# State-space convolution of 128 channels in split fp32r: a quarter of the input turned by 32x32 blocks on VectorE and through a DRAM scratch, with new orders on every engine

## What was changed

The last four blocks of 128 positions of each channel (512 of 2048) are no longer turned on TensorE. VectorE transposes them in blocks of 32x32 into `x_turned`; SyncE writes that to a DRAM scratch `blocks`, waits for it, and reads it back by four transfers into `x_blocks`, which puts the blocks where a full 128x128 transpose would; ScalarE and VectorE then split it into high and low parts, one step later than the other three groups. The low part of the readout matrix is made on GpSimd and not on VectorE. The first decay and rotation of the old chain is done by VectorE (one scaled sum and two half-height ones), and not by VectorE, ScalarE and GpSimd together. The order of the work within a step is new on GpSimd, ScalarE, VectorE and TensorE.

```diff

+PRO_GROUPS = 5
...
+        x_turned = sb("x_turned", [P, 4, 4, P // 4])
+        x_blocks = sb("x_blocks", [P, 2, 4, P])
...
+        blocks = nc.dram_tensor("blocks", [2, P, 4 * P], F32, kind="Internal")
...
+            def move_blocks(k, i):
+
+                eng.wait_ge(blocks_turned, k + 2)
+                eng.dma_start(blocks[i, :, :], x_turned[:, :, :, :].rearrange("p j c b -> p (j c b)")).then_inc(blocks_written, 16)
+                eng.wait_ge(blocks_written, k * 16 + 32)
+                rows = blocks[i, :, :].rearrange("(i t) (j n) -> j t i n", i=4, j=4)
+                for j in range(4):
+                    eng.dma_start(x_blocks[j * P // 4:(j + 1) * P // 4, i, :, :], rows[j]).then_inc(blocks_loaded[i], 16)
+
...
                     eng.dma_start(x_all[:, r, :], channel_of(x, k + 3)).then_inc(x_loaded[r], 16)
+                if exists(k, 2):
+                    move_blocks(k, u % 2)
                 if exists(k, 3):
-                    store_k(r, group_no(k, 4))
+                    store_k(r, group_no(k, MATRICES))
...
+                def readout_lo():
+                    if exists(k, 3):
+                        if first(k):
+                            eng.wait_ge(q_split, 2)
+                        eng.wait_ge(q_hi, k + 4)
+                        eng.tensor_tensor(Q[:, r3, 1, 0:NQ], Qf[:, r3 % 2, 0:NQ], Q[:, r3, 0, 0:NQ].bitcast(F32),
+                                          ALU.subtract).then_inc(q_split, 1)
+
...
                 readout_part(0)
-                tables(0)
                 readout_part(1)
-                old_sum(0)
                 readout_part(2)
                 new_lo(0)
+                old_lo(0)
                 readout_part(3)
+                tables(0)
                 new_sum(1)
-                old_lo(0)
                 old_sum(1)
-                tables(1)
                 if u == 0 and q is not None:
                     next_tables(q + 1)
+                powers_part(0)
+                readout_lo()
                 new_sum(2)
+                old_sum(2)
                 new_lo(1)
-                powers_part(0)
                 old_lo(1)
-                old_sum(2)
+                new_lo(2)
+                old_lo(2)
+                tables(1)
+                powers_part(1)
+                new_sum(3)
+                powers_part(2)
                 tables(2)
-                new_lo(2)
-                new_sum(3)
-                old_lo(2)
-                powers_part(1)
-                powers_part(2)
+                new_lo(3)
                 tables(3)
-                new_lo(3)
...
+                def blocks_high():
+                    if exists(k, 1) and not first(k):
+                        eng.wait_ge(blocks_loaded[(u + 1) % 2], (quad_of(q) * 2 + u // 2) * 64 + 64)
+                        eng.activation(U[(u + 1) % UNROLL][0][:, 12:16, :].rearrange("p c (i b) -> p i c b", i=4),
+                                       x_blocks[:, (u + 1) % 2, :, :].rearrange("p i (c b) -> p i c b", c=4),
+                                       ACT.Copy).then_inc(blocks_hi, 1)
 
...
+                tables(1)
                 input_hi(0)
                 input_hi(1)
                 new_state_hi(0)
+                old_state_hi(0)
                 new_rotation(1)
-                tables(1)
-                old_state_hi(0)
                 old_rotation(1)
                 readout_hi()
+                new_state_hi(1)
                 new_rotation(2)
-                new_state_hi(1)
+                old_rotation(2)
+                old_state_hi(1)
+                blocks_high()
+                new_state_hi(2)
+                old_state_hi(2)
+                input_hi(2)
+                new_rotation(3)
+                matrices_hi()
                 tables(2)
-                old_state_hi(1)
-                input_hi(2)
-                old_rotation(2)
-                new_state_hi(2)
-                new_rotation(3)
-                old_state_hi(2)
-                input_hi(3)
-                matrices_hi()
+                tables(3)
                 new_state_hi(3)
-                tables(3)
...
-                        src = place(d - 1, True) if d > 0 else place(3, False)
                         if d == 0:
                             eng.wait_ge(old_projected, k + 1)
                             eng.wait_ge(new_next, new_no(k - 1, 3) + 1)
                         else:
                             eng.wait_ge(old_next, old_no(k, d - 1) + 1)
-                        eng.scalar_tensor_tensor(Tr[:, place(d, True), :], SF[:, src, :], lam[:, u, 0:1], ps_old[:, P * d:P * (d + 1)],
+                        src = place(d - 1, True) if d > 0 else place(3, False)
+                        projected = ps_old[:, P * d:P * (d + 1)]
+                        eng.scalar_tensor_tensor(Tr[:, place(d, True), :] if d > 0 else projected, SF[:, src, :], lam[:, u, 0:1], projected,
                                                  ALU.mult, ALU.add).then_inc(old_scaled, 1)
+
+                def old_first():
+                    if has(k, 0, True):
+                        eng.wait_ge(old_scaled, old_no(k, 0) + 1)
+                        for half, other in ((slice(0, N), slice(N, P)), (slice(N, P), slice(0, N))):
+                            ins = eng.scalar_tensor_tensor(SF[half, place(0, True), :], SF[other, place(3, False), :], lam[other, u, 1:2],
+                                                           ps_old[half, 0:P], ALU.mult, ALU.add)
+                        ins.then_inc(old_next, 1)
 
...
+                def turn_blocks():
+                    if exists(k, 2):
+                        r = (u + 2) % UNROLL
+                        eng.wait_ge(x_loaded[r], 16 if first(k) else (quad_of(q) + (u >= 2)) * 16 + 16)
+                        if not first(k):
+                            eng.wait_ge(blocks_written, k * 16 + 16)
+                        eng.transpose(x_turned[:, :, :, :].rearrange("p j c b -> p c j b"),
+                                      x_all[:, r, L - 4 * P:L].rearrange("p (c j t) -> p c j t", c=4, j=4)).then_inc(blocks_turned, 1)
+
+                def blocks_lo():
+                    if exists(k, 1) and not first(k):
+                        hi, lo = (U[(u + 1) % UNROLL][i][:, 12:16, :].rearrange("p c (i b) -> p i c b", i=4) for i in range(2))
+                        eng.wait_ge(blocks_hi, k + 1)
+                        eng.tensor_tensor(lo, x_blocks[:, (u + 1) % 2, :, :].rearrange("p i (c b) -> p i c b", c=4),
+                                          hi.bitcast(F32), ALU.subtract).then_inc(blocks_split, 1)
 
...
                 next_decays(slice(0, UNROLL - 1))
+                old_scale(0)
                 first_state()
-                old_scale(0)
+                old_first()
+                input_lo(0)
+                new_scale(1)
+                old_scale(1)
                 tables(0)
-                new_scale(1)
-                input_lo(0)
                 input_lo(1)
+                turn_blocks()
                 if first(k):
                     first_mask()
                 output(0)
-                old_scale(1)
                 new_scale(2)
+                output(1)
+                old_scale(2)
+                tables(1)
                 kernel_lo()
-                old_scale(2)
-                readout_lo()
-                output(1)
+                tables(2)
+                blocks_lo()
                 new_scale(3)
+                tables(3)
+                input_lo(2)
+                output(2)
                 if u == 3 and q is not None:
                     eng.wait_ge(old_next, old_no(k, 2) + 1)
                 next_decays(slice(UNROLL - 1, UNROLL))
-                tables(1)
-                tables(2)
-                input_lo(2)
-                output(2)
-                input_lo(3)
                 matrices_lo()
-                tables(3)
                 output(3)
...
                 def project_old():
                     if not final(k) and not first(k):
-                        eng.wait_ge(old_scaled, old_no(k, 2) + 1)
+                        eng.wait_ge(splits, group_no(k - 1, 2) + (SPLIT_CREDIT + 1))
+                        eng.wait_ge(blocks_split, k + 1)
+                        eng.wait_ge(old_next, old_no(k, 2) + 1)
                         projection(ps_old, new_r, 4, 3).then_inc(old_projected, 1)
 
                 inputs(0)
                 inputs(1)
                 old_direct(0)
                 new_direct(0)
-                old_from_state(0)
                 old_direct(1)
                 new_direct(1)
                 inputs(2)
-                project_new()
+                old_from_state(0)
                 old_from_state(1)
                 new_from_state(1)
+                project_new()
                 old_direct(2)
                 new_direct(2)
-                inputs(3)
+                old_direct(3)
+                new_direct(3)
                 matrices()
-                old_direct(3)
```

(126 more changed lines are left out.)

9 lines of the change are left out of this document (3 added, 6 removed).

## The computation

```python
dt = exp(log_dt);  A = -exp(log_A_real) + 1j * A_imag        # (H, N)
dtA = A * dt[:, None]
Cs = (C[..., 0] + 1j * C[..., 1]) * (exp(dtA) - 1.0) / A
K = 2.0 * einsum('hn,hnl->hl', Cs, exp(dtA[:, :, None] * arange(L))).real
mask = arange(L) < length[:, None]
u = x * mask[:, None, :]
y = causal_convolution(u, K) + u * D[:, None]
out = x + y * mask[:, None, :]
```

## Where the time went without the edit

| | before |
|---|---|
| median of 3 runs | 1644.14 us |
| profiled execution, its time and its span | 1639.97 us, 1638.2 us |
| granted TensorE clock, mean | 0.994 |
| TensorE matmul busy | 1608.4 us, 98% |
| VectorE busy | 1290.7 us, 79% |
| ScalarE busy | 1343.7 us, 82% |
| GpSimd busy | 1374.3 us, 84% |
| DMA, queue of SyncE | 306.42 MB, 53.0% of 16 engines' span |

### Its profile

How to read it: one execution, slowest core, us unless ns; L and a number is a source line. 1 busy time by engine, 2 the same in 40 slices (tenths; PEclk the granted TensorE clock), 3 DMA queues, 4 the chain that set the end, 5 groups by cost and what they waited for, 6 DMA issues and landing times.

```text
span 1638.2 us, 48043 instructions
## 1 busy us (share of the span) xinstructions
PE 1608.4 (98%) x12804; PEld 1569.7 (96%) x12804; DVE 1290.7 (79%) x3353; ACT 1343.7 (82%) x3601; POOL 1374.3 (84%) x2951
## 2 busy tenths in 40 slices
PE   4999999999999999999999999999999999999998
PEld 3999999999999999999999999999999999999998
DVE  8787778878788878788787878787787877787775
ACT  4888888888888888888888888888888888888886
POOL 4888888888888888888888888888889888888884
PEclk8999999999999999999999999999999999999999
DMA  2455555555555555455555555554555555455554
GB/s 97 151 184 199 196 180 200 186 198 176 205 193 186 190 194 200 176 201 189 194 179 203 195 182 195 190 199 176 202 192 189 189 196 199 176 201 187 196 184 161
DMA packets 81186, 306.60 MB, mean 187 GB/s; under 512 B 10897, under 2 KB 48402, under 8 KB 48530
## 3 DMA queue, kind: packets, MB, share of 16 engines
q1 hardware_dynamic: 81170, 306.42, 53.0%
HBM read 167.90 MB, written 138.48 MB: 187 GB/s over the span
## 4 chain that ended last, share of the span: by engine, by line
PE 95%; DVE 2%; issue 1%; POOL 0%; ACT 0%; SPq 0%; DMA 0%; POOLq 0%; DVEq 0%; ACTq 0%
PE ps_y L1078 60%; PE ps_split L1104 14%; PE ps_new L1078 11%; PE ps_old L1078 8%; PE ps_mat L1097 2%; PE ps_mat L1098 1%; ACT state_rotated L648 0%; DVE toeplitz_proj_k L877 0%; POOL state_f L482 0%; DVE state_scaled L986 0%; DVE red L772 0%; DVE dve_prod L275 0%; DVE state_scaled L973 0%; DMA d_in<-in_L_cond_D 0%; DVE u1lo L877 0%
## 5 line engine op out<-in xcount | busy, mean ns | idle before, releaser
L648 ACT ACTIVATE state_rotated<-state_f,lam 64x128 f32<-64x128 f32 x1536 | 614.7, 400 | 41.3
L1001 DVE COPY_PREDICATED x<-mask,ps_y 128x512 f32<-128x512 uint8 x508 | 374.6, 737 | 247.3 <-issue 247.2
L1078 PE MATMUL ps_y<-readout,state 128*128 128x256 f32 x2688 | 417.4, 286 | 4.8 <-POOL state L495 4.4
L1078 PEld LDWEIGHTS ps_y<-readout,state 128*128 128x128 f32 x2688 | 370.2, 189 | 16.0 <-POOL state L495 5.4
L275 POOL TENSOR_TENSOR prod<-tab 128x256 f32<-128x256 f32 x508 | 323.7, 643 | 13.5 <-DVE readout_real L881 13.3
L1104 PE MATMUL ps_split<-ident,x 128*128 128x128 f32 x2040 | 293.3, 277 | 0.5 <-DVE u0lo L939 0.5
L482 POOL TENSOR_TENSOR state_f<-state_scaled,state_rotated 128x128 f32<-128x128 f32 x384 | 179.6, 468 | 124.3 <-DVE state_scaled L973 85.7
L489 POOL TENSOR_TENSOR state_f<-state_scaled,state_rotated 128x128 f32<-128x128 f32 x384 | 184.8, 481 | 101.8 <-ACT state_rotated L648 92.3
L501 POOL TENSOR_TENSOR state<-state_f,state 128x128 fp32r<-128x128 f32 x512 | 238.3, 465 | 1.8 <-ACT state L686 1.7
L1104 PEld LDWEIGHTS ps_split<-ident,x 128*128 128x128 f32 x2040 | 223.8, 142 | 1.1 <-issue 1.0
L1078 PE MATMUL ps_y<-toeplitz_proj_k,u0hi 128*128 128x256 f32 (+1 forms) x1024 | 186.9, 275 | 1.7 <-DVE x L996 1.7
(11 more groups left out here) (179 smaller groups left out, 3818.2 us busy)
## 6 DMA issues: line engine op xcount, KB each, us to landing
x<-in_x SPq DMA_DIRECT2D x128, 1024.0 KB, 5.3
out<-x SPq DMA_DIRECT2D x127, 1024.0 KB, 4.3
toeplitz_proj_k<-k_pad SPq DMA_DIRECT2D x256, 128.0 KB, 4.4
k_pad<-toeplitz_proj_k SPq DMA_DIRECT2D x128, 32.0 KB, 2.0
out<-x SPq DMA_DIRECT2D x1, 640.0 KB, 5.2
out<-x SPq DMA_DIRECT2D x3, 128.0 KB, 1.7
c_in<-in_L_cond_C SPq DMA_DIRECT2D x1, 64.0 KB
k_pad<-zero SPq DMA_DIRECT2D x1, 64.0 KB, 9.9
```

What stands on the lines that cost most here:

```text
L648: eng.activation(Zr[half, p, :], SF[other, src, :], ACT.Copy, scale=lam[other, r, 1:2]).then_inc(rotated, 1)
L1001: ins = eng.copy_predicated(both_, mask[:, d, :, :], bank[:, :].rearrange("p (h n) -> p h n", h=2))
L1078: ins = eng.matmul(dst, lhs[i == 2], rhs[i == 1], start=first and i == 0, stop=i == 2, skip_group_check=True)
```

## Forecast, written ahead of the run

TensorE bounded the old kernel, but SyncE's closed loop was expected to set the end: terms of 12.5 to 13.4 us, taken as 13.05, 0.6 us over today's channel for 124 channels, 1644 + 74 = 1718 us; range 1605 to 1800 us.

## Timing with the edit

The edit cost 12.8% of the run time.

The kernel after the change takes 1854.37 us (median, 1853.51 to 1855.8), beside 1644.59 us before. The ratio is 1.1279, 95% interval [1.1256, 1.1301]: 210 us slower. It was forecast slower, at 1718 us, with 1605 to 1800 us as the range, so the sign was right and the size was not.

The account below looks back on a forecast made before the run.

Parts of the forecast that it names:

- 4.47 us for the output store to land: In SyncE's loop, from the output store to the x load that waits for its landing: 4.47 us.
- 5.3 for the x load: In SyncE's loop, the x load lands 5.3 us after its issue, with the scratch write issued behind it.
- 0.7 for the scratch write behind it: In SyncE's queue, served in order, the write lands about 0.7 us after the x load, by its quarter of the bytes.
- 1.4 to 2.3 for the reads: In SyncE's loop, issuing four scratch reads at 0.35 to 0.57 us each: 1.4 to 2.3 us.
- 0.6 for the kernel store: In SyncE's loop, the kernel store's issue ahead of the next output store: 0.57 us, entered as 0.6.
- its fast side: Write lands with the x load, reads issue at 0.35 us: loop 12.1 us, about 1600 us; chance of faster 0.27.
- the Toeplitz loads: Landing after 2.4 us at best, 4.4 where a store is ahead, taken to show SyncE's queue is served in order.
- 14 us as possible: SyncE's loop per channel could reach up to 14 us if the small packets of the reads hold the store back.
- a channel of 12.45 us: The kernel before the change, from one output store to the next: 12.45 us, the base for the added time.
- 57 us off TensorE: 508 transposes fewer on TensorE at 0.112 us each: 57 us less, which by itself would give about 1587 us.
- small waits of the other engines: VectorE and GpSimd, with work gained and lost, and ScalarE, lighter, were expected to cause small waits at most.

## Looking back

### Why the sign was right and the time was 136 us too short

**Main cause.** Each channel gained a round trip through DRAM inside a closed loop of SyncE's queue: output store, its landing, x load, scratch write, its landing, four reads, kernel store, next output store. That loop takes 14.2 us a channel, where TensorE's work takes 12.1 (measured with the scratch traffic left out). With the wait for the scratch write and the four reads moved behind the output store, and nothing else changed, the kernel took 1683.9 us and not 1854.4: 170 us of the 210 are the place of that wait and of those issues. With the write issued ahead of the 1 MB load of x it took 1675.1 us. Splitting the four reads into eight of half the size took it to 2074 us, 220 us more, where four more issues of 0.43 us in 124 channels make 213. The chain of waits agrees: 72% DMA and 18% SyncE's queue, with TensorE at 2%. The rivals were that the 67 MB more in small packets hold up the DMA engines, and that the new orders and the added work on VectorE and GpSimd set the pace. Moving the wait or the write changes neither bytes nor those orders, so neither rival allows for the 170 and 179 us.

**The loop, term by term.** The forecast took 4.47 us for the output store to land, 5.3 for the x load, 0.7 for the scratch write behind it, 1.4 to 2.3 for the reads and 0.6 for the kernel store, and put the sum at 13.05 us (with the middle of the reads it is 12.9; and its fast side, without the 0.7 and with reads of 1.4, is 11.8 and not the 12.1 that it names). In the trace of the changed kernel:

```profile
810.59 0.37 SPq L373 DMA_DIRECT2D out<-x  x1
...
815.08 0.36 SPq L363 DMA_DIRECT2D x<-in_x  x1
815.49 0.43 SPq L349 DMA_DIRECT2D blocks<-x_turned  x1
822.05 1.74 SPq L353 DMA_DIRECT2D x_blocks<-blocks  x4
823.92 0.58 SPq L327 DMA_DIRECT2D k_pad<-toeplitz_proj_k  x1
824.76 0.37 SPq L373 DMA_DIRECT2D out<-x  x1
```

The x load follows the output store by 4.49 us (810.59 to 815.08), as forecast. From the issue of the x load to the first read, which the landing of the write lets go, are 6.97 us (815.08 to 822.05), not 6.0: this is the term that was too small. The reads cost 1.87 us, in the middle of their bounds. The kernel store with what follows it costs 0.84 and not 0.6. Together 14.17 us. The failed step is the x load's 5.3 us, a figure from a queue in which nothing stood behind that load. With the 256 KB write behind it the load lands after 6.1 us (median); with the scratch left out of the same kernel it lands after 5.4. That load and write share the DMA engines while both are under way is the likely reason; only the landings are measured. The 0.7 us from the landing of the load to that of the write held.

**A transfer waits for those issued ahead of it.** The forecast read this from the Toeplitz loads, which landed after 2.4 us at the least and 4.4 in the median; which of them had a store ahead these figures didn't show. The runs bear it out: with the four reads put between the output store and these loads, their median was 2.7 us. The scratch write took 6.4 us behind the x load and 2.5 us ahead of it. The Trainium skill, DMA: Bandwidth & Descriptors, section "Queues, rings and completion order", says that each DMA engine takes its descriptors in ring order; the two landings agree.

**The range was narrower than its own sum.** The forecast named 14 us as possible, if the small packets held the next transfers back. 14 us are 1.55 over 12.45 in 124 channels, 1644 + 192 = 1836 us, and yet the range ended at 1800. It also compared with a channel of 12.45 us from one pair of stores, where the mean was 12.53; that is worth 10 us the other way.

**What TensorE was to gain.** The forecast took 57 us off TensorE, 508 transposes at 0.112 us, and added that only small waits of the other engines would follow. Both failed, out of sight behind the loop. Three channels in a row, before and with the whole scratch traffic left out (length, then the busy time of TensorE, its weight loads, VectorE, ScalarE and GpSimd):

```profile
808.86:846.13 37.27, 37.27 (x301) 36.51 (x300) 28.56 (x77) 31.52 (x86) 31.32 (x68) 1.00 0.55 192
...
809.44:845.81 36.37, 36.37 (x293) 35.50 (x292) 31.37 (x84) 28.98 (x80) 33.33 (x67) 1.00 0.56 197
```

TensorE is busy throughout in both, and a channel is 0.30 us shorter, which is 37 us in 124 channels; its busy time in the whole run falls by 38 us (1608.4 to 1570.2). The transposes did cost what was forecast. Counted from the start of each group of matmuls to the start of the next, between 600 and 1400 us of either run (64 channels), they went from 104.5 to 74.9 us, 0.46 us a channel. But the products of 256 columns with the high part of the Toeplitz matrix and with the readout went from 303.7 to 319.8 us, 0.25 us a channel, and the projections gave back 0.08 of that. These are the same products in TensorE's new order; that the order is the cause is likely and wasn't tried.

Then the waits. With the scratch traffic left out the kernel took 1636 us, not 1587. Once in four channels VectorE waits 2.2 us for a product that GpSimd makes in the same step (69 us in 31 waits), and TensorE waits 1.0 us for VectorE (31 us in 31). With VectorE's angle reductions back in their old slot, and the scratch still left out, it was 1623 us, and TensorE then waited 24 us in 33 places for GpSimd's low part of the state, where it had waited 4 us in 4 before the change. So the gain was made smaller by TensorE's own products, and what remained was lost to the loop and, below it, to waits for a VectorE and a GpSimd in new orders, GpSimd being 90% busy.

**The balance.** 1854 us as changed; 1675 to 1684 with the loop opened; 1636 without the scratch's transfers; 1623 with one order restored; some 1607 if TensorE never waited more than before (1644 less 124 channels x 0.30 us, an estimate from the lengths above). The last 16 us weren't isolated further.

### What to carry to other kernels

A wait in the program order of an engine that only issues transfers can close a loop whose sum sets the time: write the loop down (which landing lets which issue go, and back to itself) and add it up before anything is saved on a compute engine. A round trip through DRAM needs its wait placed late, behind what the next channel needs. The Trainium skill, DMA: Bandwidth & Descriptors, section "Rules for kernel authors", says it in its row on overlapping DMA with compute: issue early and wait late; here moving the wait and the reads behind the output store was worth 170 us. For a landing behind or ahead of new traffic, take the one measured with traffic in the queue, and let the range cover one such microsecond per channel. And when the order of work on an engine changes, don't take the old length of its work: here TensorE kept 0.30 us a channel of a saving of 0.46.

### What the runs showed of the hardware that wasn't expected

The cost of an issue isn't always small. A read of 64 KB takes SyncE 0.43 us to issue, and four more of them per channel cost 220 us in all. The Trainium skill, DMA: Bandwidth & Descriptors, section "Issuing engines are not separate DMA queues", calls the time to initiate a DMA usually small relative to the DMA itself; inside a closed loop the measurement decides otherwise.

A wait of TensorE can cost more than its length. In the kernel after the change TensorE stood from 819.5 to 821.4 us for the load of x, and the granted clock was 1.00 before it and 0.50 (1.2 GHz) between 823.1 and 825.0 us. The columns are length, then TensorE, its weight loads, VectorE, ScalarE and GpSimd busy (instructions), the granted clock, DMA share and GB/s:

```profile
core 0: us, PE busy (x) PEld busy (x) DVE busy (x) ACT busy (x) POOL busy (x), PEclk, DMA share, GB/s
815.00:819.50 4.50, 4.50 (x37) 4.22 (x35) 3.36 (x9) 3.33 (x11) 4.30 (x9) 1.00 0.86 244
819.50:821.40 1.90, 0.04 (x1) 0.00 (x0) 1.41 (x5) 0.00 (x0) 1.66 (x3) 1.00 0.57 225
821.40:823.10 1.70, 1.63 (x9) 1.64 (x10) 0.17 (x1) 0.60 (x1) 0.00 (x0) 0.63 0.03 10
823.10:825.00 1.90, 1.90 (x12) 1.90 (x10) 1.90 (x5) 1.79 (x5) 0.97 (x3) 0.50 0.50 133
```

Eight transposes took 1.65 us right behind that wait:

```profile
821.47 1.65 PE L1162 MATMUL ps_split<-ident,x 128*128 128x128 f32 x8 [1.93 <-DMA x<-in_x]
```

They took 1.04 us where TensorE hadn't waited, in the kernel before, and 1.09 us behind a wait of 0.99 us in the kernel with the write issued ahead of the load:

```profile
820.20 1.04 PE L1104 MATMUL ps_split<-ident,x 128*128 128x128 f32 x8
...
813.44 1.09 PE L1162 MATMUL ps_split<-ident,x 128*128 128x128 f32 x8 [0.99 <-DMA x<-in_x]
```

So not every wait has this price: that kernel's mean granted clock was 0.998, and that of the changed kernel 0.967. In the changed kernel TensorE isn't what ends the channel, so the time doesn't show it, but TensorE's busy time does: 1631 us, beside 1570 us for the same matmuls with the scratch left out (mean clock 0.992).
